# Two-layer graph network: own buffers for the last block's rows, two more mask buffers, and a three-part residual load

## What was changed

The last block (15) gets own buffers for HN1, HT1 and HID, in the place of the attention logits, and its norm no longer waits for the store of block 14's hidden rows. Two more buffers for cast mask columns lie there too; tiles 4 and 5 use them, and are cast before hidden part 4 is split. ACT splits hidden part 2 ahead of the cast for tile 3. The x1 load is in three parts: pairs 0-1, pairs 2-6 behind the load of hidden part 4, and pair 7. PE's tiles 4 to 7 are written out ahead of the loop.

```diff
+        HN1L = alias("x1_norm_last", [P, F], fp32, "logits")
+        HT1L = alias("h1_t_last", [P, FK, P], fp32, "logits", 4 * F)
+        HIDL = alias("hidden_last", [P, F], fp32, "logits", 8 * F)
+        MCX = alias("mask_columns_next", [P, 2, NB, P], f32r, "logits", 4 * N)
+        def row_buffers(b):
+            return (HN1L, HT1L, HIDL) if isinstance(b, int) and b == NB - 1 else (HN1, HT1, HID)
+        def mask_of(q, j):
+            return MCX[:, q - BUFS, :, :] if isinstance(q, int) and BUFS <= q < BUFS + 2 else MC[:, j, :, :]
...
-            sp.dma_start(X1R[:, 0:CH - 1, :, :], paired(x1_dram)[:, 0:CH - 1, :, :]).then_inc(x1_in[0], 16)
+            sp.dma_start(X1R[:, 0:2, :, :], paired(x1_dram)[:, 0:2, :, :]).then_inc(x1_in[0], 16)
             store_hidden(NB - 2)
             store_x1(NB - 1)
             store_hidden(NB - 1)
             load_hidden(3)
+            sp.dma_start(X1R[:, 2:CH - 1, :, :], paired(x1_dram)[:, 2:CH - 1, :, :]).then_inc(x1_in[1], 16)
             sp.wait_ge(x1_stored, 16 * NB)
-            sp.dma_start(X1R[:, CH - 1:CH, :, :], paired(x1_dram)[:, CH - 1:CH, :, :]).then_inc(x1_in[1], 16)
+            sp.dma_start(X1R[:, CH - 1:CH, :, :], paired(x1_dram)[:, CH - 1:CH, :, :]).then_inc(x1_in[2], 16)
...
             for j in range(BUFS):
                 half_x1(j // 2, j % 2, j)
+            pool.wait_ge(x1_in[1], 16)
...
             def cast(c, t, j):
                 q = 2 * c + t
-                if past(q, BUFS):
+                if isinstance(q, int) and BUFS <= q < BUFS + 2:
+                    act.wait_ge(probs_lo_ready, UNITS)
+                elif past(q, BUFS):
                     act.wait_ge(out_summed, q - BUFS + 1)
...
             cast(1, 0, 2)
+            hidden_high(1)
             cast(1, 1, 3)
-            hidden_high(1)
             hidden_high(2)
             h1_relu(NB - 1)
+            cast(2, 0, 0)
+            cast(2, 1, 1)
             hidden_high(3)
...
             for j in range(BUFS):
                 out_half(j, j)
-                cast((j + BUFS) // 2, j % 2, j)
+                if j >= 2:
+                    cast((j + BUFS) // 2, j % 2, j)
...
-            with pe.Fori(1, NB // BUFS) as quad:
+            for j in range(BUFS):
+                aggregate(BUFS + j, j)
+            with pe.Fori(2, NB // BUFS) as quad:
...
             def norm1(b):
                 vec.wait_ge(rstd_ready, b + 1)
-                if past(b, 1):
+                if past(b, 1) and not final(b):
                     vec.wait_ge(hid_stored, 16 * b)
```

More of the change, by code:

```diff
@@ L175, in gnn_kernel @@
         hid_in = [sem(f"hid_in{n}") for n in range(4)]
-        x1_in, out_stored = [sem("x1_in0"), sem("x1_in1")], [sem("out_stored0"), sem("out_stored1")]
+        x1_in, out_stored = [sem(f"x1_in{n}") for n in range(3)], [sem("out_stored0"), sem("out_stored1")]
         dst_stored, dst_in = sem("dst_stored"), [sem(f"dst_in{h}") for h in range(HEADS)]
@@ L274, in store_hidden @@
                 passed(b)
-                sp.dma_start(hid_dram[bass.ds(b * P, P), :], HID[:, :]).then_inc(hid_stored, 16)
+                sp.dma_start(hid_dram[bass.ds(b * P, P), :], row_buffers(b)[2][:, :]).then_inc(hid_stored, 16)
             def store_x1(b):
@@ L451, in _ @@
                 if j == 2:
-                    pool.wait_ge(x1_in[1], 16)
+                    pool.wait_ge(x1_in[2], 16)
                 half_x1(CH - 2 + j // 2, j % 2, j)
@@ L560, in h1_relu @@
                 act.wait_ge(h1_transposed, b + 1)
-                nc.scalar.activation(HT1[:, :, :], PH.rearrange("p (k c) -> p k c", k=FK),
+                nc.scalar.activation(row_buffers(b)[1][:, :, :], PH.rearrange("p (k c) -> p k c", k=FK),
                                      ACT.Relu).then_inc(h1_ready, 1)
@@ L597, in cast @@
                     last = nc.scalar.activation(
-                        MC[:, j, :, half * P // 2:(half + 1) * P // 2].rearrange("p (c s) m -> p c s m", s=2),
+                        mask_of(q, j)[:, :, half * P // 2:(half + 1) * P // 2].rearrange("p (c s) m -> p c s m", s=2),
                         rows, ACT.Copy)
@@ L813, in transpose_h1 @@
                 for k in range(FK):
-                    last = nc.tensor.transpose(PH[:, k * P:(k + 1) * P], HN1[:, k * P:(k + 1) * P], ident[:, :])
+                    last = nc.tensor.transpose(PH[:, k * P:(k + 1) * P], row_buffers(b)[0][:, k * P:(k + 1) * P],
+                                               ident[:, :])
                 last.then_inc(h1_transposed, 1)
@@ L821, in hidden @@
                 for k in range(FK):
-                    last = nc.tensor.matmul(PG, HT1[:, k, :], W1[:, k, :],
+                    last = nc.tensor.matmul(PG, row_buffers(b)[1][:, k, :], W1[:, k, :],
                                             start=(k == 0), stop=(k == FK - 1))
@@ L860, in aggregate @@
                 for b in range(lo, hi):
-                    last = nc.tensor.matmul(AC[j], MC[:, j, b, :], HO[:, b, :],
+                    last = nc.tensor.matmul(AC[j], mask_of(q, j)[:, b, :], HO[:, b, :],
                                             start=(b == 0), stop=(b == NB - 1))
@@ L1060, in norm1 @@
                 vec.wait_ge(rstd_ready, b + 1)
-                if past(b, 1):
+                if past(b, 1) and not final(b):
                     vec.wait_ge(hid_stored, 16 * b)
-                nc.vector.tensor_scalar(HN1[:, :], X1[:, :], mv[:, 0:1], rstd[:, 0:1], ALU.subtract, ALU.mult)\
+                nc.vector.tensor_scalar(row_buffers(b)[0][:, :], X1[:, :], mv[:, 0:1], rstd[:, 0:1], ALU.subtract, ALU.mult)\
                     .then_inc(norm1_ready, 1)
@@ L1067, in hidden @@
                 vec.wait_ge(hid_summed, b + 1)
-                nc.vector.tensor_tensor(HID[:, :], PG, B1[:, :], ALU.add).then_inc(hid_ready, 1)
+                nc.vector.tensor_tensor(row_buffers(b)[2][:, :], PG, B1[:, :], ALU.add).then_inc(hid_ready, 1)
             def slot(ib, h, parity):
```

## What the kernel has to compute

```python
h = relu(layernorm(x))
ht = (h @ W0) per head                       # 4 heads of 256
e = leaky_relu(src[:, None] + dst[None, :], 0.01) + adj
x = x + mean over heads of (softmax(e) @ ht)
h = relu(layernorm(x))
A = (adj != 0)
x = x + (A @ (h @ W1 + b1)) / A.sum(axis=0)[:, None]
```

## The kernel as it stood

| what | us |
|---|---|
| median of 3 runs (588.38 to 595.82) | 593.96 |
| the profiled execution's own time | 591.1 |
| its span | 589.3 |
| POOL writes the last block's rstd (L427), start and duration | 522.03, 0.57 |
| ACT splits hidden part 2 and 3 (L605, two instructions together) | 1.99 |
| the x1 load (L384, 1792 KB), issue to landing | 10.0 |
| DVE: hidden_low of parts 2 and 3 (L1109), start and busy time | 526.99, 2.35 |
| ACT: split of hidden part 4 (L605), start | 536.14 |

### Profiler output for the unedited kernel

How to read it: one execution, slowest core, us unless ns; L and a number is a source line. 1 busy time by engine, 2 the same in 40 slices (tenths; PEclk the granted TensorE clock), 3 DMA queues, 4 the chain that set the end, 5 groups by cost and what they waited for, 6 DMA issues and landing times.

```text
span 589.3 us, 8989 instructions
## 1 busy us (share of the span) xinstructions
PE 527.6 (90%) x2992; PEld 308.1 (52%) x2992; DVE 455.2 (77%) x586; ACT 453.9 (77%) x379; POOL 31.5 (5%) x64
## 2 busy tenths in 40 slices
PE   6998889997988989797989798979989899878996
PEld 6843335453645545454555454535545455556885
DVE  6567868897969697787888798969887796637984
ACT  3477968998879797979799799878997987254860
POOL 3100000000000000000000000000000000001221
PEclk7799999998989899999999899989998999999999
DMA  8029428999999999999999999999999999961111
GB/s 307 7 73 304 94 50 152 229 204 222 210 196 237 198 229 190 221 182 233 208 225 204 227 209 213 222 211 234 200 232 202 229 204 214 196 225 63 40 41 45
DMA packets 300263, 108.76 MB, mean 185 GB/s; under 512 B 284720, under 2 KB 295360, under 8 KB 297680
## 3 DMA queue, kind: packets, MB, share of 16 engines
q1 hardware_dynamic: 300208, 108.45, 85.8%
q10 hardware_dynamic: 32, 0.01, 0.0%
HBM read 30.81 MB, written 6.32 MB: 63 GB/s over the span
## 4 chain that ended last, share of the span: by engine, by line
SPq 40%; PE 27%; DMA 10%; issue 9%; DVE 7%; ACT 7%; POOLq 0%; DVEq 0%; ACTq 0%
SPq L305 17%; SPq L313 14%; PE ps_q L796 9%; PE ps_relu L861 8%; DMA probs_hi_t<-probs_hi 7%; PE ps_q L805 3%; SPq L323 3%; ACT logits L548 2%; ACT ps_relu L540 2%; PE ps_q L772 2%; SPq L275 1%; SPq L297 1%; DVE logits L1015 1%; DVE probs_lo L1024 1%; ACT probs_hi L556 1%
## 5 line engine op out<-in xcount | busy, mean ns | idle before, releaser
L796 PE MATMUL ps_q<-h_w_split,probs_hi_t 128*128 128x512 f16 x1024 | 254.7, 394 | 40.9 <-DMA probs_hi_t<-probs_hi 39.3
L796 PEld LDWEIGHTS ps_q<-h_w_split,probs_hi_t 128*128 128x128 f16 x1024 | 95.8, 100 | 161.0 <-issue 39.1
L540 ACT ACTIVATE ps_relu<-dst_rows,src_bias 128x2048 f32<-128x2048 f32 x63 | 124.0, 1969 | 59.0 <-DVE small L1015 58.6
L1015 DVE CUSTOM_DVE_ANT_0 logits<-ps_relu,adj_rows 128x2048 f32<-128x2048 f32 x48 | 110.0, 2291 | 53.1 <-PE ps_relu L782 50.9
L805 PE MATMUL ps_q<-h_w_split,probs_lo_t 128*128 128x256 f16 x1024 | 122.3, 273 | 0.7 <-DMA probs_lo_t<-probs_lo 0.7
L1024 DVE SCALAR_TENSOR_TENSOR probs_lo<-logits,small,probs_hi 128x2048 f16<-128x2048 f32 x48 | 112.7, 2348 | 4.8 <-ACT probs_hi L556 4.8
L805 PEld LDWEIGHTS ps_q<-h_w_split,probs_lo_t 128*128 128x128 f16 x1024 | 100.0, 98 | 24.8 <-DMA probs_lo_t<-probs_lo 1.5
L548 ACT ACTIVATE logits<-logits,small 128x2048 f32<-128x2048 f32 x48 | 95.5, 1989 | 0.0
L556 ACT ACTIVATE probs_hi<-logits,small 128x2048 f16<-128x2048 f32 x48 | 95.4, 1988 | 0.0
L861 PE MATMUL ps_relu<-hidden_split,mask_columns 128*128 128x512 f32 x256 | 60.0, 393 | 2.8 <-DVE hidden_split L1109 1.5
L861 PEld LDWEIGHTS ps_relu<-hidden_split,mask_columns 128*128 128x128 f32 x256 | 47.8, 188 | 13.6 <-DVE hidden_split L1109 2.2
(11 more groups left out here) (89 smaller groups left out, 320.4 us busy)
## 6 DMA issues: line engine op xcount, KB each, us to landing
adj_rows<-in_adj SPq DMA_DIRECT2D x16, 1024.0 KB, 6.5
dst_rows<-dst_scratch SPq DMA_DIRECT2D x4, 1024.0 KB, 5.5
x_all<-in_x SPq DMA_DIRECT2D x4, 512.0 KB, 6.8
x<-in_x SPq DMA_DIRECT2D x16, 128.0 KB, 2.5
x_scratch<-x SPq DMA_DIRECT2D x16, 128.0 KB, 1.9
hidden_scratch<-hidden SPq DMA_DIRECT2D x16, 128.0 KB, 2.3
out<-out_rows SPq DMA_DIRECT2D x16, 128.0 KB, 1.7
x_in<-x_scratch SPq DMA_DIRECT2D x1, 1792.0 KB, 10.0
```

The source lines that it names most:

```text
L540: nc.scalar.activation(R[:, :], rows, ACT.Relu, scale=(1.0 - SLOPE) / SLOPE, bias=src[:, bass.ds(u, 1)]).then_inc(relu_ready, 1)
L796: last = nc.tensor.matmul(ACC[parity][:, :], TA[:, e, b, :], H[:, h, b, :], start=(h == 0 and b == 0), stop=False)
L1015: nc.vector.tensor_tensor_reduce(out=logits_of(h, parity), in0=R[:, :], in1=ADJ[:, parity, :], scale=-1.0, scalar=3.0e38, op0=ALU.add, op1 ...
```

## Expected

PE sets the end with 192 nearly gapless matmuls, so only their start counts. Gains of 1.4 + 1.2 + 0.5 = about 3.1 us off 593.96 give 590.9 us, range 586.5 to 594.8.

## Measured

New time over old: 0.9923, so faster.

| | before | changed |
|---|---|---|
| median of 22 runs each, us | 591.6 (588.38 to 595.82) | 587.28 (584.83 to 591.02) |
| ratio of the times | | 0.9923 (95% interval 0.9904 to 0.9943) |
| span of the profiled execution, us | 589.3 | 584.9 |

The changed kernel is faster by 0.6 to 1.0%: 591.6 us times 0.0077 is 4.6 us, with 3.4 to 5.7 us for the interval; the medians differ by 4.3 us.

What follows compares the result with a forecast made beforehand.

Steps and rivals of the forecast that it cites:

- one wait: Norm of block 15, idle 4.93 us for the store of block 14's hidden rows; without it the norm can start at 522.6.
- TensorE gained less than the norm: Before block 15's transposes: PE gains less than the norm's 4 us, since its own order binds next.
- the cast of tile 3: On ACT, now behind the split of hidden part 2: its end moves from 522.55 to about 524.1 us.
- the two removed waits: PE's waits of 2.14 us for block 15's norm and 1.23 for the hidden split, forecast to give 1.4 and 1.2.
- block 15's transposes: On PE, after tile 3's first six matmuls: start moves from 527.13 to about 525.7, a gain of 1.4 us.
- the wait behind them: PE's wait for the hidden split on DVE, behind block 15's transposes: it goes, which gives 1.23 us.
- the wait ahead of tile 4: PE's 1.22 us wait for tile 4's cast shrinks to about 0.7, set by tile 0's finish: 0.5 us gained.
- the loop keep its pace: PE's loop over the output tiles: no change in its pace was forecast.
- the middle part of the x1 load: Slower case: 1280 KB lands past 541.5, slows hidden part 4's load; PE stalls some 5 us, 596 us; over 2% slower 0.01.

## Review

### Why the prediction was right, and where its sum was short

**The cause was the one named.** The prediction said that TensorE's last 192 matmuls run without a gap, so that only their start counts, and that this start hung on one wait: block 15's norm waited for the store of block 14's hidden rows, in a buffer that both blocks shared. That is the main cause of the gain: with nothing but own buffers for block 15 in the kernel before, the last eight matmuls of the first four output tiles start 3.17 us earlier, counted from layer 2's first matmul, against 3.20 us with the whole change, and the timed ratio is 0.9950 (0.9930 to 0.9971) against 0.9923 (0.9904 to 0.9943). With own buffers and split load both taken out of the changed kernel, and all else kept, the ratio is 1.0012 (0.9985 to 1.0039).

**Why the store was late was right as well, and this makes two parts of the change stand in for each other.** The prediction put the late store down to the 1792 KB load issued 5.6 us ahead of it. In the four kernels that have this load, the 128 KB store took 4.2 to 4.8 us to land, and landed 0.3 to 0.4 us after the load. In the four with 512 KB ahead it took 1.7 us, and there the load had landed within 0.2 us of the store's issue: the store was quick because the load was out of its way. The Trainium skill, in "DMA: Bandwidth & Descriptors", section "Queues, rings and completion order", says that each DMA engine consumes the descriptors of a ring in order, though completion is not in order of issue. The traces agree, with a store that lands just after the load in all four. What the prediction did not say is that the split load removes most of the wait by itself. With the shared buffers and the wait put back into the changed kernel and the load left split, the wait costs DVE 1.85 us instead of 4.93, and the last eight matmuls start only 0.8 us later than with the whole change, of which some 0.5 us belongs to residual rows that landed late in that execution (an estimate). With the load whole and the buffers own, they start at the same time within 0.01 us. Both kernels measured a ratio of 0.9939. So the two gains do not add. The split load as the only change to the kernel before was not run.

**TensorE gained less than the norm, as forecast.** The norm of block 15 started 4.2 us earlier and the last eight matmuls 3.2, since the cast of tile 3 and TensorE's own order bind next. In the changed kernel TensorE waits 0.23 us for that cast.

**The term that was mis-sized: 2.6 us for the two removed waits, which measured 3.2.** The prediction read 1.4 us for block 15's transposes and 1.2 for the wait behind them. The first was short by 0.35 us (1.76): mostly, the cast of tile 3 ended 5.45 us behind layer 2's first matmul, not the 5.7 estimated. The second was short by 0.3: from the start of the transposes to the next matmuls it was 1.67 us before and 0.13 after, so 1.54 were saved, where the row's idle time said 1.23. The 0.44 us of the two transposes had stood in the open between two waits, and now other matmuls follow 0.13 us behind their start. Together that is 3.3 us, and 0.1 was lost again further on. The term for the wait ahead of tile 4 (0.5) measured 0.4, and with the two mask buffers taken out of the changed kernel the span ended 0.3 us later.

**The rest held.** The prediction let the loop keep its pace: from tile 4 to the end it took 48.42 us before and 48.45 in the changed kernel. It feared that the middle part of the x1 load, moved behind the load of hidden part 4, would land too late for POOL and slow that hidden load. It did not land late: issued at 529.75 us it landed 7.1 us later, at about 536.9, and POOL first used it for tile 4, at 542.62. It did slow the hidden load, by 0.1 us: from that load's issue to ACT's split of the rows it takes 2.73 to 2.80 us in the four kernels with the load split in three, and 2.61 to 2.68 in the four without. That is about the 0.1 us lost above. The last x1 part took 7.3 us instead of 2.8, for rows that the last two tiles need, and cost nothing. The new order of cast and split is worth about 0.2 us: counted from ACT's first cast, the matmuls behind the transposes start at 6.95 us with it and at 7.11 with the old one, the same within 0.01 us in every trace with own buffers. That own buffers alone came within 0.03 us of the whole change owes 0.1 us to casts that began earlier in that execution.

**The absolute time was 3.6 us below the forecast of 590.9, mostly by its base.** The forecast was taken off the median of three runs, 593.96; over 22 runs the kernel before takes 591.6. That is 2.4 of the 3.6 us. In the two later series the kernel before took 589.92 and 590.58 us, so the base alone moves by more than a third of the gain. The other 1.2 us is the gain: 3.1 forecast, 4.3 between the medians, 3.6 in the traces. That the measured time lay inside the range of 586.5 to 594.8 says little for the sum; the starts in the traces say more.

**What stays open** is whether the 0.7 us between traces and medians is real. The interval of the ratio, 3.4 to 5.7 us, holds both, and the changed kernel with its x1 load in the old form, whose trace gains 3.6 us too, measured a ratio of 0.9939, which is 3.6 us. One possible source is seen but not counted. In the changed kernel with both removals undone, TensorE was nearly idle for 3 us around the late norm (busy 0.47 of 3.0), and the granted clock then fell to 0.50 of full speed, 1.2 instead of 2.4 GHz; ten matmuls took 1.67 us longer. The kernel before, with 0.44 us busy in 3.8, kept its clock at 1.00 in the execution that was profiled. If it falls in some of the others, which no trace here shows, the own buffers save that too. The Trainium skill, in "TensorE: Matmul & The Clock Gate", section "What's actually happening", describes a gate with these two levels that is set by how busy the array was; the trace shows both levels and the idle stretch ahead of the fall.

### What to carry to other kernels

When a small store stands on the path, look at what was issued to the same queue ahead of it: the wait that names the store may be paid to a large load. There are then two cures, a buffer that needs no wait and a load that is split or moved behind. Here either one in place of both measured 0.9939, against 0.9923 for both, with overlapping intervals: price the second by what is left of the wait after the first. When a wait is removed, price it by starts (from what the engine did before the wait to what it did behind it) and count down to the next chain in its place: here the norm won 4.2 us and the matmuls 3.2. Two traces are best compared from a common event; here the start of layer 2 alone wandered by 3 us over the eight traces.

### What the hardware showed that was not expected

Two traces with a gap at the same place went different ways. In the kernel before TensorE was busy for 0.44 us in a stretch of 3.8, and the granted clock stayed at 1.00. In the changed kernel with both removals undone it was busy for 0.44 us in 3.1, a shorter stretch, and the clock fell to its lower level (0.66 and 0.50 as means of the next two stretches of 2 us): six matmuls of 128x512 took 2.52 us instead of 1.65. So such a gap can cost more than itself, and one trace does not tell whether it will.

And the 128 KB store took 1.7 us to land when the 512 KB load ahead of it had just landed, and 4.2 to 4.8 us when the 1792 KB load ahead of it was still under way: it landed 0.3 to 0.4 us after that load.
